# An autoencoder's x turned in 32x32 blocks by VectorE and added in 16 array tiles, decoder in plain fp32

## Chip, cores and metric

One core of one Trainium2 chip runs the kernel. The metric is the device time of one execution in microseconds (us).

## What is computed

```python
h = sigmoid(x @ w + b)      # x 1024x10202, w 10202x32, b 32, all fp32
y = sigmoid(h @ w.T)        # y 1024x10202, fp32
```

x (41.8 MB) is read once and y (41.8 MB) is written once. x holds about one entry of 8.0 in a thousand, the rest is zero; the kernel treats it as dense.

## The kernel before

x and y are cut into 8 row tiles of 128 rows (`TILES`). A row tile of x is loaded in 5 chunks of 2048 columns (1 MB each, the last a little narrower) by SyncE's queue, two row tiles deep in `x_sb`; a row tile of y is stored in the same 5 chunks. A row tile goes through 20 rounds of 512 columns (`round_step`). In a round TensorE transposes four 128x128 blocks of x into a PSUM bank (`turn`, line 398), VectorE copies the bank to `turned` (line 321), and two rounds later (`LAG`) TensorE multiplies the four turned blocks with `w_sb`, each into its own 32 columns of the array and 32 partitions of `sum_ps` (`add_round`, line 404, plain fp32; each such matmul stands in the trace as two passes, each with a weight load of its own). `copy_quarters` (line 332) and `add_quarters` (line 411, a matmul with `same_d`) add the four partial sums and replicate the sum on all four groups of 32 partitions. ScalarE takes the sigmoid with the bias (`encode`, line 252) and VectorE splits h into a rounded and a residual part (line 338), against a stack `w_stack` of w's rounded and residual parts, so that one fp32r matmul of 128 rows gives the logits (`decode`, line 423). ScalarE takes their sigmoid 1024 columns at a time (line 244), from two logit buffers of two PSUM banks each.

On TensorE rounds of one row tile are interleaved with the decoding of the row tile before it, three pairs of banks behind (`BEHIND`); the order is written out for the first two row tiles and then looped. The stack of w is made in these first two row tiles (`fill`, lines 444, 351, 257), after w has been brought into column blocks (`turn_w_blocks`, lines 367, 432, 276). SyncE issues loads and stores in one order; a load of row tile t+2 follows the last transpose of the chunk it overwrites.

Of the kernel before, what the change touches and what calls it, by code (L numbers as in the profile page):

```python
# [5 lines left out]
def rec_autoencoder(nc: bass.Bass, x: bass.AP, w: bass.AP, b: bass.AP, y: bass.AP):  # L6
# [10 lines left out]

    f32 = mybir.dt.float32
    f32r = mybir.dt.float32r
# [5 lines left out]
    P = 128  # L32
    GROUPS = P // D
    TILES = ROWS // P
    BLOCKS = -(-V // P)
    LAST = V - (BLOCKS - 1) * P
    ROUND = 4
    ROUNDS = BLOCKS // ROUND
    CHUNK_ROUNDS = 4
    CHUNK = CHUNK_ROUNDS * ROUND * P  # L40
    CHUNKS = ROUNDS // CHUNK_ROUNDS
    BANK = 512
    PAIR = 2 * BANK
    PAIRS = -(-V // PAIR)
    BEHIND = 3
    LAG = 2
    SPLIT_AT = 4
    H_COPIES = 2
    TURNED = 4
    FILLS = BLOCKS // ROUND  # L50
    HALVES = 2
    FILL_FROM = 6
    assert V > (PAIRS - 1) * PAIR and BLOCKS % (ROUND * CHUNK_ROUNDS) == 0 and ROUNDS == 2 * PAIRS
# [4 lines left out]
    def chunk_cols(c):  # L58
        return slice(c * CHUNK, min(V, (c + 1) * CHUNK))

    def pair_cols(k):
        return slice(k * PAIR, min(V, (k + 1) * PAIR))

    ctx = ExitStack()
    with ctx:  # L65
# [6 lines left out]
        def sem(name):  # L72
            return ctx.enter_context(nc.semaphore(name))

        x_sb = sb("x_sb", [P, 2 * CHUNKS, CHUNK])
        y_sb = sb("y_sb", [P, CHUNKS, CHUNK])
        w_sb = sb("w_sb", [P, BLOCKS, D])
        w_stack = sb("w_stack", [P, BLOCKS * P], f32r)
        turned = sb("turned", [P, TURNED, ROUND * P])
        quarters = sb("quarters", [P, P])  # L80
        h_sb = sb("h_sb", [P, 2, P])
        h_stack = sb("h_stack", [P, 2, P], f32r)
        bias = sb("bias", [P, 1])
        warm = sb("warm", [1, 1])
        ident = sb("ident", [P, P])
# [4 lines left out]
        w_raw = w_sb[:, :, :].rearrange("p (m e) d -> p m (e d)", e=ROUND)  # L90
        w_half_turned = y_sb[:, :, :].rearrange("p a b -> p (a b)")[:, 0:BLOCKS * D].rearrange(
            "k (m q) -> k m q", q=P)

        parts = y_sb[:, :, :].rearrange("p a b -> p (a b)").rearrange("p (c g d) -> p c g d", g=GROUPS, d=D)

        turn_ps = [pb(f"turn_ps{i}", [P, BANK]) for i in range(2)]
        sum_ps = [pb(f"sum_ps{i}", [P, BANK]) for i in range(2)]
        logit_ps = [pb(f"logit_ps{i}", [P, PAIR]) for i in range(2)]


        w_loaded = sem("w_loaded")
        w_padded = sem("w_padded")
        w_half_ready = sem("w_half_ready")
        w_blocks_turned = sem("w_blocks_turned")
        w_blocks_ready = sem("w_blocks_ready")
# [3 lines left out]
        part_rounded = sem("part_rounded")  # L109
        part_left = sem("part_left")  # L110
        parts_copied = sem("parts_copied")
        w_turned = sem("w_turned")
        w_stacked_dve = sem("w_stacked_dve")
        w_stacked_act = sem("w_stacked_act")

        x_loaded = [sem(f"x_loaded{i}") for i in range(2 * CHUNKS)]
        round_turned = sem("round_turned")
        round_copied = sem("round_copied")
        round_summed = sem("round_summed")
        quarters_copied = sem("quarters_copied")  # L120
        sum_ready = sem("sum_ready")
        h_ready = sem("h_ready")
        h_split = sem("h_split")

        logits_ready = sem("logits_ready")
        probs_ready = sem("probs_ready")
        stored = [sem(f"stored{i}") for i in range(CHUNKS)]

        def half(i):
            return slice(i * BLOCKS // HALVES, (i + 1) * BLOCKS // HALVES)  # L130

        def fill_bank(f):
            return logit_ps[f // 2 % 2][:, f % 2 * BANK:(f % 2 + 1) * BANK]

        def fill_stack(f):
            return w_stack[:, f * BANK:(f + 1) * BANK]

        def fills_after(t, r):

            at = ROUNDS * t + r - FILL_FROM - 1  # L140
            return [at, at + 1] if at % 2 == 0 and 0 <= at < FILLS else []


        whole = (ROUNDS - 1) * ROUND * P
        quads = (V - whole) // ROUND
        spread = quads // 16 * 16
        left = V - whole - quads * ROUND
        w_loads = [
            (w_raw[:, 0:ROUNDS - 1, :], w[0:whole, :].rearrange("(m p e) d -> p m (e d)", p=P, e=ROUND)),
            (w_raw[0:spread, ROUNDS - 1, :],  # L150
             w[whole:whole + spread * ROUND, :].rearrange("(p e) d -> p (e d)", e=ROUND)),
            (w_raw[spread:quads, ROUNDS - 1, :],
             w[whole + spread * ROUND:V - left, :].rearrange("(p e) d -> p (e d)", e=ROUND)),
            (w_raw[quads:quads + 1, ROUNDS - 1, 0:left * D],
             w[V - left:V, :].rearrange("(p e) d -> p (e d)", e=left)),
        ]
        W_LOADS = len(w_loads)
        SHARE = BANK // P
        SHARES = ROUNDS // SHARE
# [3 lines left out]
        @block.sync  # L163
        def _(sp):
            def load(t, parity, c):
                cols = chunk_cols(c)
                slot = parity * CHUNKS + c
                sp.dma_start(x_sb[:, slot, 0:cols.stop - cols.start],
                             x_tiles[t, :, cols]).then_inc(x_loaded[slot], 16)

            def store(t, k):

                if k % 2:
                    cols = chunk_cols(k // 2)
                    sp.wait_ge(probs_ready, PAIRS * t + k + 1)
                    sp.dma_start(y_tiles[t, :, cols],
                                 y_sb[:, k // 2, 0:cols.stop - cols.start]).then_inc(stored[k // 2], 16)

            def tile_step(t, parity, loads, stores, late_stores):
                for r in range(ROUNDS):  # L180
                    if loads and r % CHUNK_ROUNDS == CHUNK_ROUNDS - 1:
                        sp.wait_ge(round_turned, ROUNDS * t + r + 1)
                        load(t + 2, parity, r // CHUNK_ROUNDS)
                    if r % 2:
                        k = r // 2
                        if k < BEHIND and late_stores:
                            store(t - 2, PAIRS - BEHIND + k)
                        if k >= BEHIND and stores:
                            store(t - 1, k - BEHIND)

            for n, (to, rows) in enumerate(w_loads):
                if n == 1:
                    sp.wait_ge(w_padded, 1)
                sp.dma_start(to, rows).then_inc(w_loaded, 16)  # L194
            for t in range(2):
                for c in range(CHUNKS):
                    load(t, t, c)
            tile_step(0, 0, True, False, False)
            tile_step(1, 1, True, True, False)
            with sp.Fori(0, (TILES - 4) // 2) as i:  # L200
                for e in range(2):
                    tile_step(2 * i + 2 + e, e, True, True, True)
            for t in range(TILES - 2, TILES):
                tile_step(t, t % 2, False, True, True)
            for k in range(BEHIND):
                store(TILES - 2, PAIRS - BEHIND + k)
            for k in range(PAIRS):
                store(TILES - 1, k)
            for c in range(CHUNKS):
                sp.wait_ge(stored[c], 16 * TILES)  # L210

        @block.gpsimd
        def _(pool):
            steps = [0]

            def step(ins):

                steps[0] += 1
                ins.then_inc(pool_step, 1)
                pool.wait_ge(pool_step, steps[0])  # L220

            nc.gpsimd.memset(w_raw[:, ROUNDS - 1, :], 0.0).then_inc(w_padded, 1)
            step(nc.gpsimd.memset(ident[:, :], 0.0))
            step(nc.gpsimd.affine_select(out=ident[:, :], in_=ident[:, :], compare_op=ALU.not_equal, fill=1.0,
                                         base=0, pattern=[[-1, P]], channel_multiplier=1))
            step(nc.gpsimd.memset(same_d[:, :], 0.0))
            for g in range(GROUPS):
                v = same_d[:, :].rearrange("p (g d) -> p g d", d=D)
                ins = nc.gpsimd.affine_select(out=v, in_=v, compare_op=ALU.not_equal, fill=1.0,
                                              base=-g * D, pattern=[[0, GROUPS], [-1, D]], channel_multiplier=1)  # L230
                if g < GROUPS - 1:
                    step(ins)
            ins.then_inc(consts_ready, 1)

        @block.scalar
        def _(act):
            def decode(t, k, first):
                cols = pair_cols(k)
                n = cols.stop - cols.start
# [19 lines left out]
            def tile_step(t, parity):  # L259

                for k in range(PAIRS):
                    if k == 1:
                        encode(t - 1, parity)
# [259 lines left out]
```

## Time and profile before

| | before |
|---|---|
| median of 3 runs | 235.74 us (235.45 to 235.86) |
| span of the profiled execution, first to last instruction | 234.0 us |
| moved between HBM and SBUF | 85.07 MB |
| PE, DVE, ACT busy | 208.9, 130.6, 100.2 us |
| mean granted TensorE clock | 0.988 of 2.4 GHz |

The profiled execution is shown by its span alone; the 1.7 us between its span and the median are outside the first and the last instruction. PE is TensorE's matmuls and PEld its weight loads, DVE is VectorE, ACT ScalarE, SP SyncE; a q behind a name is that engine's instruction stream as issuer. L404 is line 404 of the kernel. "Mean ns of one" is from an instruction's start to its modelled end, so neighbours overlap.

### The profile page before, as it was taken

How to read it: one execution, taken by the hardware profiler on the slowest of the kernel's cores; microseconds unless marked ns; L12 is line 12 of the kernel's file. 1: busy time of each engine (PE TensorE's matmuls, PEld its weight loads, DVE VectorE, ACT ScalarE, POOL GpSimd, SP SyncE). 2: the span in 40 equal slices, each digit the busy share in tenths (PEclk: the TensorE clock that was granted, in tenths of full speed). 3: DMA queues.
4: the chain of work that ended last, by engine and by line, in shares of the span. 5: the costliest groups of instructions: out<-in, count | busy, mean ns of one | idle time of the engine just before them, and what ended most of it. 6: DMA issues, size and time to landing. Idle time of an engine off the chain costs nothing.

```text
span 234.0 us, 5555 instructions
## 1 busy us (share of the span) xinstructions
PE 208.9 (89%) x2196; PEld 135.0 (58%) x2196; DVE 130.6 (56%) x203; ACT 100.2 (43%) x117; POOL 2.3 (1%) x12
## 2 busy tenths in 40 slices
PE   0286999999999999999999999999999999997830
PEld 0263777776666666666666666666666666664310
DVE  0479777875656556565665656556565666652000
ACT  2066122134345353544444345353544445347960
POOL 3000000000000000000000000000000000000000
PEclk9999999999999999999999999999999999999995
DMA  5999999657999999999999999999998455546997
GB/s 151 373 424 423 422 422 420 277 179 269 380 405 415 417 410 401 421 408 423 422 424 422 422 423 419 422 423 423 423 421 335 200 237 239 242 179 266 413 416 333
DMA packets 12491, 85.07 MB, mean 364 GB/s; under 512 B 1512, under 2 KB 1630, under 8 KB 4286
## 3 DMA queue, kind: packets, MB, share of 16 engines
q1 hardware_dynamic: 12286, 84.89, 89.2%
q8 instruction: 9, 0.15, 0.3%
q10 hardware_dynamic: 192, 0.00, 0.0%
q14 instruction: 4, 0.03, 0.0%
HBM read 43.09 MB, written 41.79 MB: 363 GB/s over the span
## 4 chain that ended last, share of the span: by engine, by line
PE 84%; ACT 4%; DVE 3%; SPq 2%; DMA 2%; issue 1%; ACTq 0%; DVEq 0%
PE turn_ps L398 34%; PE sum_ps L404 24%; PE logit_ps L423 19%; PE logit_ps L444 4%; ACT y_sb L244 4%; PE logit_ps L432 2%; SPq L194 2%; DMA w_sb<-in_L_rec_w_dram 2%; PE sum_ps L411 1%; DVE turned L321 1%; DVE y_sb L361 1%; DVE y_sb L358 1%; DVE y_sb L367 0%; ACTq L65 0%; ACT h_sb L252 0%
## 5 line engine op out<-in xcount | busy, mean ns | idle before, releaser
L321 DVE COPY turned<-turn_ps 128x512 f32<-128x512 f32 x152 | 105.0, 691 | 68.3 <-PE turn_ps L398 68.1
L244 ACT ACTIVATE y_sb<-logit_ps 128x1024 f32<-128x1024 f32 x80 | 80.7, 1021 | 84.0 <-PE logit_ps L423 84.0
L398 PE MATMUL turn_ps<-ident,x_sb 128*128 128x128 f32 (+1 forms) x640 | 100.3, 280 | 3.0 <-DVE turned L321 3.0
L398 PEld LDWEIGHTS turn_ps<-ident,x_sb 128*128 128x128 f32 (+1 forms) x640 | 72.6, 140 | 28.3 <-issue 16.6
L404 PE MATMUL sum_ps<-turned,w_sb 128*32 128x128 f32 (+1 forms) x1280 | 67.9, 285 | 0.0
L423 PE MATMUL logit_ps<-w_stack,h_stack 128*128 128x512 f32 (+1 forms) x160 | 58.1, 445 | 2.9 <-ACT y_sb L244 2.8
L404 PEld LDWEIGHTS sum_ps<-turned,w_sb 128*32 128x32 f32 (+1 forms) x1280 | 25.3, 108 | 26.9 <-issue 26.6
L423 PEld LDWEIGHTS logit_ps<-w_stack,h_stack 128*128 128x128 f32 x160 | 23.9, 188 | 19.9 <-issue 12.3
L257 ACT CAST w_stack<-logit_ps 128x512 fp32r<-128x512 f32 x10 | 5.9, 586 | 19.9 <-PE logit_ps L444 19.9
L432 PE MATMUL logit_ps<-ident,y_sb 128*128 128x128 f32 x20 | 4.3, 387 | 10.3 <-DVE y_sb L367 10.3
L444 PE MATMUL logit_ps<-ident,y_sb 128*128 128x128 f32 x80 | 10.9, 279 | 0.0
L367 DVE STREAM_TRANSPOSE y_sb<-w_sb 128x512 f32<-128x512 f32 x5 | 4.8, 1088 | 9.1 <-DMA w_sb<-in_L_rec_w_dram 9.1
L444 PEld LDWEIGHTS logit_ps<-ident,y_sb 128*128 128x128 f32 x80 | 8.6, 141 | 1.8 <-issue 1.8
L432 PEld LDWEIGHTS logit_ps<-ident,y_sb 128*128 128x128 f32 x20 | 3.2, 199 | 11.1 <-issue 10.2
L351 DVE CAST w_stack<-logit_ps 128x512 fp32r<-128x512 f32 x10 | 6.9, 691 | 2.4 <-PE logit_ps L444 2.4
L252 ACT ACTIVATE h_sb<-sum_ps,bias 128x128 f32<-128x128 f32 x8 | 2.9, 367 | 8.4 <-PE sum_ps L411 8.4
L276 ACT COPY w_sb<-logit_ps 128x512 f32<-128x512 f32 x5 | 2.9, 585 | 8.2 <-PE logit_ps L432 7.9
L324 DVE COPY turned<-turn_ps 128x384 f32<-128x384 f32 x8 | 4.5, 557 | 2.0 <-PE turn_ps L398 2.0
L411 PE MATMUL sum_ps<-quarters,same_d 128*128 128x128 f32 x16 | 3.8, 321 | 0.0
L338 DVE TENSOR_TENSOR h_stack<-h_sb,h_stack 64x128 fp32r<-64x128 f32 x8 | 2.3, 289 | 2.1 <-ACT h_stack L252 1.9
L411 PEld LDWEIGHTS sum_ps<-quarters,same_d 128*128 128x128 f32 x16 | 2.4, 188 | 1.6 <-issue 1.4
L282 ACT COPY y_sb<-y_sb 128x1280 f32<-128x1280 f32 x2 | 2.5, 1260 | 1.5 <-DVE y_sb L361 1.5
(17 smaller groups left out, 18.5 us busy)
## 6 DMA issues: line engine op xcount, KB each, us to landing
x_sb<-in_r_x_dram SPq DMA_DIRECT2D x32, 1024.0 KB, 11.7
out_dram<-y_sb SPq DMA_DIRECT2D x32, 1024.0 KB, 7.8
x_sb<-in_r_x_dram SPq DMA_DIRECT2D x8, 1005.0 KB, 12.5
out_dram<-y_sb SPq DMA_DIRECT2D x8, 1005.0 KB, 8.1
bias<-in_L_rec_b_dram ACTq DMA_DIRECT2D x4, 0.1 KB, 3.3
w_sb<-in_L_rec_w_dram SPq DMA_DIRECT2D x1, 56.0 KB
w_sb<-in_L_rec_w_dram SPq DMA_DIRECT2D x1, 0.5 KB
w_sb<-in_L_rec_w_dram SPq DMA_DIRECT2D x1, 3.0 KB
```

Of the source, the lines that this page charges most:

```text
L194: sp.dma_start(to, rows).then_inc(w_loaded, 16)
L244: nc.scalar.activation(y_sb[:, k // 2, at:at + n], logit_ps[k % 2][:, 0:n], ACT.Sigmoid).then_inc(probs_ready, 1)
L257: nc.scalar.copy(fill_stack(f), fill_bank(f)).then_inc(w_stacked_act, 1)
L321: nc.vector.tensor_copy(turned[:, slot, :], turn_ps[r % 2][:, :]).then_inc(round_copied, 1)
L351: nc.vector.tensor_copy(fill_stack(f), fill_bank(f)).then_inc(w_stacked_dve, 1)
L367: nc.vector.transpose(w_half_turned[:, ms, :].rearrange("k m (q e) -> k m e q", e=ROUND), w_raw[:, ms, :].rearrange("p m (e d) -> p m e d" ...
L398: ins = nc.tensor.transpose(bank[0:n, j * P:(j + 1) * P], x_sb[:, slot, at:at + n], ident[:, :])
L404: ins = nc.tensor.matmul(sum_ps[parity][j * D:(j + 1) * D, 0:P], w_sb[0:n, ROUND * r + j, :], turned[0:n, r % TURNED, j * P:(j + 1) * P], ...
L411: nc.tensor.matmul(sum_ps[parity][:, 0:P], same_d[:, :], quarters[:, :], start=True, stop=True).then_inc(sum_ready, 1)
L423: ins = nc.tensor.matmul(out, h_stack[:, parity, :], w_stack[:, at:at + n], start=True, stop=True)
L432: ins = nc.tensor.transpose(fill_bank(n)[:, j * P:(j + 1) * P], w_half_turned[:, n * SHARE + j, :], ident[:, :])
L444: ins = nc.tensor.transpose(fill_bank(f)[:, j * P:(j + 1) * P], lhs, ident[:, :])
```

## The change

x is worked on in two bands of four row tiles (`BANDS`, `T`). All four row tiles' chunks of one number n are loaded (4 MB), into three such slots (`NX`). VectorE turns each 128x2048 chunk of x in place, in 32x32 blocks, out of SBUF into SBUF. TensorE then adds each run of 32 columns with four matmuls, one for each group g of 32 partitions (32x32 weights, 128 moving columns: 32 rows of each of the four row tiles); run c goes to array columns `q = run % 4`, so that 16 matmuls in succession use 16 tiles of the array, with one PSUM bank for each g. There are 319 runs in a band: 1276 matmuls a band, 2552 in all, in two passes each. For this w is copied to all four partition groups (`w_rep`, through 20 fp32 matmuls and 20 ScalarE copies). The transposes of x on TensorE, VectorE's PSUM copies, the identity, the split of h and the stack of w go.

The decoder multiplies 32 rows of h with 32 rows of w (`w_cols`, made by VectorE) in plain fp32, two matmuls of 512 columns in neighbouring row groups of the array for each step; 10 steps for a row tile, 80 in all, one ScalarE sigmoid of 1024 columns for each. Decoding of band 0 begins when all of band 0 is added, and lies between the adds of band 1; band 1 is decoded at the end. SyncE issues 24 loads ahead of everything, then 16 pairs of a load and a store, then 24 stores. Nothing is looped.

```diff
+    CHUNK = 2048;  T = 4;  NX = 3;  PART = 4096;  BANK = 512   # BANDS 2, CHUNKS 5, LOADS 10, RUNS 64, BUILDS 20
+    STEPS = [(m, a, s) for m in range(PARTS) for s in range(2) for a in ((0, 2) if m < 2 else (0,))]
 @block.sync
+            def load(n, t):
+                slot = n % NX * T + t
+                if t == 0 and n >= NX:
+                    sp.wait_ge(x_added, n - NX + 1)
+                sp.dma_start(x_sb[:, slot, ...], x_tiles[n // CHUNKS * T + t, :, cols]).then_inc(x_loaded[slot], 16)
+            for n in range(CHUNKS + 1):
+                for t in range(T): load(n, t)
+            for n in range(CHUNKS + 1, LOADS):
+                for t in range(T):
+                    load(n, t)
+                    store(done // CHUNKS, done % CHUNKS)   # waits for the steps of its chunk
+                    done += 1
+            for s in range(done, ROWS // P * CHUNKS): store(s // CHUNKS, s % CHUNKS)
 @block.vector
+            def runs(m):
+                nc.vector.transpose(w_runs[0:n, m].rearrange("p i d -> p d i"), w_raw[0:n, m].rearrange("p j d -> p d j"))
+            def columns(m):
+                nc.vector.transpose(w_cols[0:n, m, :].rearrange("k (i j) -> k j i", j=Q), w_raw[0:n, m, :, :])
+            def turn(n, t):
+                nc.vector.transpose(x_sb[:, slot, 0:width], x_sb[:, slot, 0:width]).then_inc(x_turned, 1)
+            def copy_quarters(band):           # four copies of 128x128
+                dve.wait_ge(x_added, CHUNKS * (band + 1))
+            for n in range(LOADS):
+                if n < PARTS: runs(n)
+                for t in range(T):
+                    turn(n, t)
+                    if n == CHUNKS and t == 1: copy_quarters(0)
+                if n == PARTS - 1:
+                    for m in range(PARTS): columns(m)
+            copy_quarters(1)
 @block.tensor
+            def add(n):
+                pe.wait_ge(x_turned, T * (n + 1))
+                for c in range(last):
+                    q = run % G
+                    for g in range(G):
+                        ins = nc.tensor.matmul(
+                            sum_ps[g][q * D:(q + 1) * D, 0:T * Q].rearrange("p (t i) -> p t i", i=Q),
+                            w_rep[g * Q:g * Q + K, run, :],
+                            x_sb[g * Q:g * Q + K, slots, c * Q:(c + 1) * Q],
+                            start=(run < G), stop=(run + G >= ALL_RUNS))
+                ins.then_inc(x_added, 1)
+            def decode(band, t, first, stop):
+                for i in range(first, stop):
+                    m, a, s = STEPS[i]
+                    for e in range(2):
+                        at = slice((a + e) * Q, (a + e + 1) * Q)
+                        ins = nc.tensor.matmul(logit_ps[u % 2][:, e * BANK:(e + 1) * BANK],
+                                               h_sb[at, band, t, :], w_cols[at, m, s * BANK:(s + 1) * BANK])
+            build(0, 8); add(0); build(8, 16); add(1); build(16, BUILDS)
+            for n in range(2, CHUNKS): add(n)
+            add_quarters(0)
+            decode(0, 0, 0, 4); add(CHUNKS); decode(0, 0, 4, N_STEPS)
+            for n in range(CHUNKS + 1, LOADS):
+                ...                            # eight steps of band 0 ahead of each
+                add(n)
+            add_quarters(1)
+            for t in range(T): decode(1, t, 0, N_STEPS)
```

## Rows read from the trace of the kernel before

**Rows 1.** The profile's page: span, busy time of the engines, chain that ended last

```profile
span 234.0 us, 5555 instructions
PE 208.9 (89%) x2196; PEld 135.0 (58%) x2196; DVE 130.6 (56%) x203; ACT 100.2 (43%) x117; POOL 2.3 (1%) x12
PE 84%; ACT 4%; DVE 3%; SPq 2%; DMA 2%; issue 1%; ACTq 0%; DVEq 0%
```

**Rows 2.** Windows: length, busy (count) by engine, granted clock, DMA share, GB/s

```profile
0.00:5.00 5.00, 0.00 (x0) 0.00 (x0) 0.00 (x0) 1.49 (x2) 2.27 (x12) 1.00 0.46 128
5.00:10.00 5.00, 0.00 (x0) 0.00 (x0) 0.95 (x2) 0.00 (x0) 0.00 (x0) 1.00 1.07 344
10.00:40.00 30.00, 26.68 (x281) 19.20 (x281) 24.57 (x34) 11.48 (x15) 0.00 (x0) 1.00 1.01 422
40.00:65.00 25.00, 25.00 (x280) 17.23 (x278) 16.83 (x27) 8.16 (x12) 0.00 (x0) 1.00 0.77 284
65.00:176.00 111.00, 111.00 (x1207) 71.19 (x1205) 66.36 (x107) 49.54 (x56) 0.00 (x0) 1.00 1.01 418
176.00:211.00 35.00, 35.00 (x383) 22.49 (x381) 20.58 (x32) 15.85 (x17) 0.00 (x0) 1.00 0.57 233
211.00:225.00 14.00, 11.08 (x57) 4.92 (x54) 1.35 (x5) 12.50 (x15) 0.00 (x0) 1.00 0.88 364
225.00:234.00 9.00, 0.11 (x1) 0.00 (x0) 0.00 (x0) 1.16 (x2) 0.00 (x0) 0.70 0.87 362
```

**Rows 3.** DMA issues: KB each, median us to landing; and SyncE's first issues in the timeline

```profile
x_sb<-in_r_x_dram SPq DMA_DIRECT2D x32, 1024.0 KB, 11.7
0.80 4.45 SPq L194 DMA_DIRECT2D w_sb<-in_L_rec_w_dram  x4
```

**Rows 4.** Groups of instructions by form: busy us, mean ns of one, idle before

```profile
L321 DVE COPY turned<-turn_ps 128x512 f32<-128x512 f32 x152 | 105.0, 691 | 68.3 <-PE turn_ps L398 68.1
L324 DVE COPY turned<-turn_ps 128x384 f32<-128x384 f32 x8 | 4.5, 557 | 2.0 <-PE turn_ps L398 2.0
L332 DVE COPY quarters<-sum_ps 128x128 f32<-128x128 f32 x8 | 2.2, 281 | 0.9 <-PE sum_ps L404 0.9
L252 ACT ACTIVATE h_sb<-sum_ps,bias 128x128 f32<-128x128 f32 x8 | 2.9, 367 | 8.4 <-PE sum_ps L411 8.4
L244 ACT ACTIVATE y_sb<-logit_ps 128x1024 f32<-128x1024 f32 x72 | 73.0, 1024 | 76.2 <-PE logit_ps L423 76.2
L398 PE MATMUL turn_ps<-ident,x_sb 128*128 128x128 f32 x632 | 99.5, 280 | 3.0 <-DVE turned L321 3.0
```

**Rows 5.** The window of VectorE's five 128x512 transposes of w, line 367

```profile
9.04:14.00 4.96, 4.80 (x5) 1.00 1.01 420
```

**Rows 6.** Timeline of TensorE, 120.4 to 121.4 us: start, length, instructions

```profile
120.46 0.60 PE L398 MATMUL turn_ps<-ident,x_sb 128*128 128x128 f32 x4
120.99 0.42 PE L404 MATMUL sum_ps<-turned,w_sb 128*32 128x128 f32 x8
```

**Rows 7.** Timeline of TensorE, 211.5 to 214 us: two rounds of adds in succession

```profile
212.18 0.65 PE L404 MATMUL sum_ps<-turned,w_sb 128*32 128x128 f32 x16
```

**Rows 8.** Line 404 in windows of 20 ns: PE (in flight), PEld (in flight), clock, DMA

```profile
120.98:121.00 0.02, 0.01 (x3) 0.02 (x3) 1.00 1.95 812
121.00:121.02 0.02, 0.02 (x4) 0.02 (x6) 1.00 0.95 402
```

**Rows 9.** DMA queue that loads instructions, 60 to 108 us: packets, MB, share

```profile
q8 instruction: 4, 0.07, 0.5%
```

**Rows 10.** The same stretch in the windows

```profile
60.00:108.00 48.00, 48.00 (x524) 30.82 (x523) 28.62 (x46) 21.49 (x24) 0.00 (x0) 1.00 1.01 409
```

**Rows 11.** Timeline of ScalarE, from 214 us: sigmoids of logits in succession

```profile
214.94 11.22 ACT L244 ACTIVATE y_sb<-logit_ps 128x1024 f32<-128x1024 f32 x12
```

More of the change, by code:

```diff
@@ L108, in rec_autoencoder @@
         pool_step = sem("pool_step")
[L109 to L119, printed above, removed]
+        x_loaded = [sem(f"x_loaded{i}") for i in range(NX * T)]
@@ L135, in fill_stack @@
[L135 to L147, printed above, removed]
-        w_loads = [
[L149 to L155, printed above, removed]
-        ]
@@ L157, in rec_autoencoder, with build_bank, step_number @@
-        W_LOADS = len(w_loads)
-        SHARE = BANK // P
-        SHARES = ROUNDS // SHARE
+        evacuated = sem("evacuated")
+        stored = [sem(f"stored{k}") for k in range(CHUNKS)]
+        def build_bank(n):
+            return logit_ps[n // 2 % 2][:, n % 2 * BANK:(n % 2 + 1) * BANK]
+        def step_number(band, t, i):
+            return BAND_STEPS * band + 1 + N_STEPS * t + i
+        whole = (V - 2 * PART) // Q
+        spread = whole // 16 * 16
+        tail = V - 2 * PART - whole * Q
@@ L161, in rec_autoencoder @@
+        W_LOADS = [sum(m == part for m, _, _ in w_loads) for part in range(PARTS)]
+        filled = [P, P, 2 * Q]
         block = ctx.enter_context(nc.Block())
@@ L179, in tile_step @@
[L179 to L189, printed above, removed]
@@ new lines, in store @@
+            def store(tile, k):
+                cols = chunk_cols(k)
+                sp.wait_ge(evacuated, step_number(tile // T, tile % T, 0) + chunk_done(k))
+                sp.dma_start(y_tiles[tile, :, cols], y_sb[:, k, 0:cols.stop - cols.start]).then_inc(stored[k], 16)
+            for m, to, rows in w_loads:
+                if m == 2:
+                    sp.wait_ge(w_padded, 1)
+                sp.dma_start(to, rows).then_inc(w_loaded[m], 16)
+            for n in range(CHUNKS + 1):
+                for t in range(T):
+                    load(n, t)
@@ L212, in _ @@
+            done = 0
+            for n in range(CHUNKS + 1, LOADS):
+                for t in range(T):
+                    load(n, t)
+                    store(done // CHUNKS, done % CHUNKS)
+                    done += 1
+            for s in range(done, ROWS // P * CHUNKS):
+                store(s // CHUNKS, s % CHUNKS)
+            for k in range(CHUNKS):
+                sp.wait_ge(stored[k], 16 * (ROWS // P))
         @block.gpsimd
@@ L390, in _ @@
+            for n in range(LOADS):
+                if n < PARTS:
+                    runs(n)
+                for t in range(T):
+                    turn(n, t)
+                    if n == CHUNKS and t == 1:
+                        copy_quarters(0)
+                if n == PARTS - 1:
+                    for m in range(PARTS):
+                        columns(m)
+            copy_quarters(1)
         @block.tensor
         def _(pe):
-            def turn(t, parity, r):
-                bank = turn_ps[r % 2]
-                slot = parity * CHUNKS + r // CHUNK_ROUNDS
-                for j in range(ROUND):
-                    at = (r % CHUNK_ROUNDS * ROUND + j) * P
-                    n = P if (r, j) != (ROUNDS - 1, ROUND - 1) else LAST
-                    ins = nc.tensor.transpose(bank[0:n, j * P:(j + 1) * P], x_sb[:, slot, at:at + n], ident[:, :])
-                ins.then_inc(round_turned, 1)
@@ L414, in decode @@
-            def decode(t, parity, k, free):
-                if k == 0:
-                    pe.wait_ge(h_split, t + 1)
-                if free:
-                    pe.wait_ge(probs_ready, PAIRS * t + k - 1)
-                cols = pair_cols(k)
-                for at in range(cols.start, cols.stop, BANK):
-                    n = min(BANK, cols.stop - at)
-                    out = logit_ps[k % 2][:, at - cols.start:at - cols.start + n]
-                    ins = nc.tensor.matmul(out, h_stack[:, parity, :], w_stack[:, at:at + n], start=True, stop=True)
-                ins.then_inc(logits_ready, 1)
@@ L491, in _, with build @@
-            pe.wait_ge(round_copied, ROUNDS * TILES)
-            for r in range(ROUNDS - LAG, ROUNDS):
-                add_round(last, r)
-            decode(TILES - 2, 1 - last, PAIRS - BEHIND, True)
-            add_quarters(TILES - 1, last)
-            for k in range(PAIRS - BEHIND + 1, PAIRS):
-                decode(TILES - 2, 1 - last, k, True)
-            for k in range(PAIRS):
-                decode(TILES - 1, last, k, True)
+            def build(first, stop):
+                for n in range(first, stop):
+                    m, a, s = n // 8, n // 2 % 4, n % 2
+                    if a == 0 and s == 0:
+                        pe.wait_ge(w_runs_ready, m + 1)
+                    if n >= 4:
+                        pe.wait_ge(w_rep_ready, n - 3)
+                    rows = w_runs[a * Q:(a + 1) * Q, m, s * BUILD_RUNS:(s + 1) * BUILD_RUNS, :]
+                    nc.tensor.matmul(build_bank(n), same_d[a * Q:(a + 1) * Q, :], rows.rearrange("p c d -> p (c d)"),
+                                     start=True, stop=True).then_inc(w_spread, 1)
@@ new lines, in add @@
+            def add(n):
+                band, k = divmod(n, CHUNKS)
+                pe.wait_ge(x_turned, T * (n + 1))
+                if band == 0:
+                    pe.wait_ge(w_rep_ready, min(BUILDS, RUNS // BUILD_RUNS * (k + 1)))
+                if band and k == 0:
+                    pe.wait_ge(quarters_copied, band)
+                slots = slice(n % NX * T, (n % NX + 1) * T)
+                last = min(RUNS, ALL_RUNS - k * RUNS)
+                for c in range(last):
+                    run = k * RUNS + c
+                    K = Q if run < ALL_RUNS - 1 else LAST
+                    q = run % G
+                    for g in range(G):
+                        ins = nc.tensor.matmul(
[4 more added lines that the diff above has]
+                ins.then_inc(x_added, 1)
@@ new lines, in free, with add_quarters @@
+            def free(u):
+                if u >= 2:
+                    pe.wait_ge(evacuated, u - 1)
+            def add_quarters(band):
+                pe.wait_ge(quarters_copied, band + 1)
+                u = BAND_STEPS * band
+                free(u)
+                nc.tensor.matmul(logit_ps[u % 2][:, 0:T * P], same_d[:, :],
+                                 quarters[:, :, :, :].rearrange("p t g i -> p (t g i)"),
+                                 start=True, stop=True).then_inc(sum_ready, 1)
@@ new lines, in _ @@
+            pe.wait_ge(consts_ready, 1)
+            build(0, 8)
+            add(0)
+            build(8, 16)
+            add(1)
+            build(16, BUILDS)
+            for n in range(2, CHUNKS):
+                add(n)
+            pe.wait_ge(w_rep_ready, BUILDS)
+            add_quarters(0)
+            pe.wait_ge(w_cols_ready, PARTS)
+            decode(0, 0, 0, 4)
+            add(CHUNKS)
+            decode(0, 0, 4, N_STEPS)
+            for n in range(CHUNKS + 1, LOADS):
+                at = (n - CHUNKS) * 8
+                for i in range(at, at + 8):
+                    if N_STEPS <= i < T * N_STEPS:
+                        decode(0, i // N_STEPS, i % N_STEPS, i % N_STEPS + 1)
+                add(n)
@@ L503 @@
+            for i in range((LOADS - CHUNKS) * 8, T * N_STEPS):
+                decode(0, i // N_STEPS, i % N_STEPS, i % N_STEPS + 1)
+            add_quarters(1)
+            for t in range(T):
+                decode(1, t, 0, N_STEPS)
 _INS = ['r_x', 'L0_rec_w', 'L0_rec_b']
```

387 lines of the change are left out of this document (100 added, 287 removed).

## Prediction

> **What bounds the kernel now.** I read the page first. TensorE is busy 89% of the span and carries 84% of the chain that ended last [rows 1], which looks like a TensorE bound. The windows say otherwise for most of the time [rows 2]: from 10 to 40 and from 65 to 176 us the DMA share is 1.01 at 418 to 422 GB/s, so the transfers are the bound there, though TensorE shows busy. Elsewhere the rate falls. Against 422 GB/s the stretches lose: first 10 us 3.5 + 0.9, 40 to 65 us 25 x (1 - 284/422) = 8.2, 65 to 176 us 1.1, 176 to 211 us 35 x (1 - 233/422) = 15.7, 211 to 225 us 1.9, last 9 us 1.3: 32.6 us. The 85.07 MB at 422 GB/s take 201.6 us, and both make up the span of 234. From 176 to 211 us the loads are done, and TensorE alone sets the pace of the stores. A change can win only in these 32.6 us, and it loses for each us in which the DMA queue has nothing to do. So I cost the change as: bytes at 422 GB/s, plus stretches without a transfer. One chunk (1.045 MB in the mean) takes 2.48 us.
>
> **The engines' new work.** *VectorE, a turn of 128x2048.* Nothing before turns x on VectorE. The nearest price below is a streamed copy: 691 ns for 512 columns, 557 for 384, so 1.05 ns a column and 155 ns fixed [rows 4], 2.30 us for 2048. The nearest above is the transpose of w: five of 512 columns in 4.80 us [rows 5], 0.96 each, 1.87 ns a column, 3.84 us for 2048. That one scatters its output over steps of 16 bytes, the new one writes what it reads, in place and contiguous. I take 2.30 and keep 3.84. The six transposes of w, scattered as the old ones, cost 1024 x 1.87 = 1.92 us each. Nothing excludes that they cost more, but there are only six.
>
> The Trainium skill (SBUF — State Buffer, § Door 1: The DMA port swizzle) says that an access which leaves its 16-byte line pays a penalty, and steps of 16 bytes leave it each time; Vector Engine (DVE) Microarchitecture Reference, §3.8, has the transpose sustain one element per cycle per lane. By these two the 2.30 would stand; rows 5 show 1.8 times that for a scattered output and can't separate the causes.
>
> *TensorE, an add of one chunk.* It is 64 runs x 4 matmuls in two passes of 128 columns: 512 passes, each with a weight load. A pass of 128 fp32 columns takes (600 - 280)/3 = 107 ns from start to start, 280 being the whole length of the last one [rows 4, 6]. Four matmuls in four column tiles share it: eight passes in 0.42 us, 16 in 0.65 us [rows 6, 7]. If all 16 tiles share it too, a chunk is 16 x 2 x 0.107 = 3.4 us; if only four do, 64 x 2 x 0.107 = 13.7 us. Issue could hold it: in 20 to 40 ns three to four matmuls and six weight loads are in flight [rows 8], some 4 ns an instruction, so the 64 instructions of 16 matmuls need about 0.26 us beside 0.22 of array time, 4.1 us a chunk. And the code has to be loaded: four packets of 0.07 MB in all lie beside 524 + 523 records of TensorE [rows 9, 10], so a packet for each 260 instructions, at a share of 0.5% of 16 engines over 48 us, 0.96 us each. A chunk's 1024 instructions are four packets, 3.9 us if hidden behind each other. I take 5 us for an add, between them, and keep 3.4 and 13.7. The code of about 10,900 TensorE instructions is some 0.7 MB against 0.15 now: 0.55 MB, 1.3 us of DMA time.
>
> *Decoder.* A pass of 512 columns is 4 x 0.107 = 0.43 us, a matmul 0.86. The two of a step lie in different row groups and, I take it, run together: 0.86 us; one after the other 1.72. The sigmoid of a step is 11.22/12 = 0.94 us in succession [rows 11], and with the hand-over between the two buffers I count 0.98 a step. That is 2.0 us a chunk of stores against 2.48 of DMA: hidden while it runs together.
>
> *Gone at no gain of their own:* transposes, PSUM copies, h split, stack. They lay in the stretch bound by TensorE (40 to 65 us, 176 to 211) and in stretches bound by DMA; what they free is in the sum below because the sum is made anew.
>
> **The sum, in order of time.** w comes in rows of 4 KB instead of 512 bytes; its issue was 4.45 us [rows 3]. I let 3.5 us be lost at the start instead of 4.4. Then w (1.3 MB) is in at 6.6 us, and chunk k of x at 6.6 + 2.48k. The 24 loads issued ahead and the first of the pairs end at 68.5. (Slots are free in time: load 13 waits for the first add, done at 24 us, and the queue runs dry only at 36.)
>
> VectorE has the fourth chunk at 16.5 and its turn done at 18.8. From there it is behind the loads: 18 more turns to the second of load group 5, 18 x 2.30 = 41.4, and five transposes of w, 9.6, end at 69.8. TensorE keeps up: 20 builds of 0.86 and five adds of 5 us are 42 us of work. The fifth add starts at 65.2 (when VectorE has two turns still to do) and ends at 70.2. Then come, in a row: four copies of 281 ns to `quarters` (1.1), `add_quarters` (1.1), the sigmoid of h over 512 columns (0.367 + 384 x 0.00083 = 0.7, the slope from 1024 columns in 1.02 [rows 4]), three steps with the first one's matmul ahead of it (4.0), and 1.5 us from issue to the first bytes: the first store flows at 78.6. **Queue empty from 68.5 to 78.6: 10.1 us.** What is behind it: all other loads stand behind this store in SyncE's order.
>
> From there 15 loads and 20 stores take 35 x 2.48 = 86.7 us, to 165.3. TensorE has 40 steps and five adds to place beside them, 64 us; VectorE 15 turns, 35 us. Both are hidden. The last load lands at 152.9 (30th of the 35). Turn 2.3, add 5, then the same row of 1.1 + 1.1 + 0.7 + 4.0 + 1.5: band 1's first store flows at 168.6. **Empty: 3.3 us.** Twenty stores, 49.5, to 218.1; the end as before, 1.3; the code's bytes, 1.3: span 220.7. With the 1.7 us between span and median: **222.4 us**, 5.7% below 235.74. With adds of 3.4 us it is 220.
>
> **Rivals.** (1) *VectorE turns at the old transposes' rate,* 3.84 us. 19 turns in a row ahead of the first decoding cost 1.54 more each, 29.3, one more before band 1, 1.5: 253 us, slower than before. For it: the only transposes in the trace run so [rows 5]. Against: their scattered output. It ends on the other side once a turn takes more than 2.30 + 13.3/20 = 2.97 us.
>
> (2) *An add takes 13.7 us,* since row groups don't share the array's time, or close to it because issue or code loading holds the 1024 instructions. Then the fifth add ends at 18.8 + 5 x 13.7 + 12 builds x 0.86 = 98; five adds and 40 steps, 108 us, become the bound of the second part, and the last add ends near 208 in place of 160: 270 us. Break-even is an add of 9.9 us, 19 ns a pass. For it: in a row of four tiles 27 ns a pass is the densest that lasts [rows 6, 7]. Against: that is four tiles' array time, and within a group the starts are under 7 ns apart [rows 8].
>
> The Trainium skill speaks for this rival: TensorE: Matmul & The Clock Gate, Part 1, states that start-to-start never drops below about 25 ns however small the matmul, which would make 512 x 25 ns = 12.8 us of an add and about 262 us in all. Rows 8 show three passes starting within 20 ns, so over distinct tiles the floor doesn't hold for a burst; whether it does over 1276 matmuls no row tells. The same page (Part 3) gives about 4 ns between starts of distinct tiles, with 16 tiles in use.
>
> (3) *A decoding step takes 1.8 us,* the two row groups one after the other, or the granted clock at 1.2 GHz. In the whole of before it is 2.4 GHz until TensorE has finished, 0.70 only in the last window [rows 2]; the new TensorE pauses in the load phase. Then the second part is 97 us of TensorE, and the last 40 steps, 72 us, outlast the stores' 49.5: 252 us.
>
> (4) *No change:* partial forms of the above that cancel the gain.
>
> **Chances.** Forecast 0.52; rival 1 0.22; rival 2 0.16; rival 3 0.07; no change 0.03. Within 0.2% is what a measurement of this kernel can't tell from no change. Faster 0.52, same 0.03, slower 0.45. The forecast's own range is 217 to 229 (adds of 3.4 to 7 us, a turn up to 2.5). The range that leaves out rival 2 and its like reaches to rival 1: 217 to 256.
>
> **What would show each step.** In the trace after: mean of the in-place transpose near 2300 ns (3840 for rival 1), VectorE nearly without gaps from 19 to 70 us; adds in blocks of 5 us (13.7) with TensorE waiting for VectorE between them; DMA at 422 GB/s save for one gap near 70 us of ten us and one near 166 of three; sigmoids in succession at 0.98 us a step; granted clock 1.0 during adds. I would be wrong if the turn is above 2.97 us, the add above 9.9, or if the loads themselves run slower because VectorE, which reads and writes SBUF, disturbs their writes.

## The result: 353.87 us against 235.72, half as long again

The changed kernel takes 353.87 us in the median of 4 runs (353.12 to 355.09), before 235.72 on the same chip: a ratio of 1.501 (95% interval 1.497 to 1.504). 222.4 was forecast, with a range of 217 to 256; the sign and the size are both missed.

The page after. Columns as on the page of before; PEclk and GB/s are in 40 slices of 8.8 us.

```profile
span 351.9 us, 11275 instructions
PE 257.3 (73%) x5468; PEld 132.4 (38%) x5468; DVE 103.4 (29%) x54; ACT 94.0 (27%) x104; POOL 2.5 (1%) x10
PEclk9996558555555558565655555555555555555555
GB/s 233 427 420 417 166 401 4 243 230 123 361 23 103 4 74 339 71 204 406 425 165 210 414 413 158 125 368 220 76 356 169 2 117 346 311 346 306 351 245 355
q8 instruction: 42, 0.69, 0.8%
L285 PE MATMUL sum_ps<-x_sb,w_rep 32*32 32x128 f32 x5104 | 110.4, 399 | 70.3 <-issue 65.5
L233 DVE STREAM_TRANSPOSE x_sb<-x_sb 128x2048 f32<-128x2048 f32 (+1 forms) x40 | 90.9, 2293 | 114.4 <-DMA x_sb<-in_r_x_dram 114.3
```

Three things stand out. The turn of x costs 2.29 us, as forecast from the copies [rows 4], and not the 3.84 of rows 5; VectorE now waits 114 us for x. The transfers reach 420 GB/s in few slices. And TensorE waits 65.5 us ahead of its adds for "issue", for nothing that the profile shows as a releaser, while the granted clock, 1.00 nearly throughout before [rows 2], is at half for most of the span.

The windows after (length, busy and count by engine, clock, DMA share, GB/s) give the stages: load phase to 120, second part to 280, decoding of band 1 from there.

```profile
20.00:41.00 21.00, 11.57 (x514) 9.01 (x516) 20.53 (x11) 0.00 (x0) 0.00 (x0) 0.70 0.82 341
41.00:120.00 79.00, 55.75 (x2064) 37.77 (x2062) 29.79 (x19) 6.45 (x12) 0.00 (x0) 0.54 0.45 175
172.00:280.00 108.00, 78.70 (x1890) 42.49 (x1890) 25.43 (x15) 23.97 (x25) 0.00 (x0) 0.50 0.60 234
280.00:352.00 72.00, 63.84 (x160) 20.52 (x160) 0.00 (x0) 41.12 (x41) 0.00 (x0) 0.50 0.70 291
```

What an add looks like: TensorE's timeline (start, length, count, idle before). The first row runs beside full loads, the second beside loads that end midway, the third and fourth beside nearly no transfer; then comes the last chunk, again with nearly none from 267.77 on.

```profile
27.80 2.52 PE L285 MATMUL sum_ps<-x_sb,w_rep 32*32 32x128 f32 x128 [2.92 <-issue]
33.99 2.81 PE L285 MATMUL sum_ps<-x_sb,w_rep 32*32 32x128 f32 x128 [3.67 <-issue]
54.81 1.89 PE L285 MATMUL sum_ps<-x_sb,w_rep 32*32 32x128 f32 x128 [1.67 <-issue]
58.54 2.55 PE L285 MATMUL sum_ps<-x_sb,w_rep 32*32 32x128 f32 x128 [1.84 <-issue]
...
267.77 2.82 PE L285 MATMUL sum_ps<-x_sb,w_rep 32*32 32x128 f32 x128 [1.46 <-issue]
271.23 2.82 PE L285 MATMUL sum_ps<-x_sb,w_rep 32*32 32x128 f32 x128 [0.64 <-issue]
274.68 2.17 PE L285 MATMUL sum_ps<-x_sb,w_rep 32*32 32x128 f32 x96 [0.64 <-issue]
```

Inside a chunk the blocks are of exactly 128 passes, that is 128 matmul passes and 128 weight loads, 256 instructions, close to the 260 for each packet of the code queue [rows 9, 10]. They follow each other in 3.46 us where hardly anything else moves (271.23 - 267.77, 274.68 - 271.23), in 6.2 us beside full loads (27.80 to 33.99, at 417 GB/s) and in 5.4 after that (33.99 to 39.36, at 235 GB/s in the mean). The longest single wait is 5.1 us, ahead of the block of 140.43. A chunk is four of them: 14 us in the last one (262.9 to 276.9), 20 in the first (20.3 to 40.8). The windows of two blocks with nearly no transfer, the first at the full clock and the second at half:

```profile
54.81:58.54 3.73, 1.89 (x128) 1.56 (x128) 1.39 (x1) 0.00 (x0) 0.00 (x0) 1.00 0.02 4
271.23:274.68 3.45, 2.82 (x128) 2.13 (x128) 0.00 (x0) 0.00 (x0) 0.00 (x0) 0.50 0.02 5
```

The passes of the first take 1.89 us in place of 2.82, and the next block comes no sooner. So neither the clock nor the array sets the pace of the blocks. The code queue in a window of 0.4 us shows the next block's packet one us after a block began:

```profile
q8 instruction: 1, 0.02, 17.9%
```

This is from 268.8 to 269.2 us. So the packet for the block of 271.23 starts to move while the block of 267.77 is running, and up to 2.4 us lie between it and the first use of what it brings. One block at a time is on its way. Beside full loads the packet starts later: the one ahead of the block of 33.99 starts at 31.5 us, 3.7 after the block of 27.80 began, and 2.5 us again lie between it and its use. The loads lengthen the wait ahead of the packet.

### The profile page after: what moved, and what is told of

Read it like the earlier page. It is cut to its first block, busy times and chain, and to the rows that moved or that the text cites. A ratio compares the mean times of both kernels' runs of the same rounds, so it can differ in the third digit from the quotient of the medians.

```text
span 351.9 us, 11275 instructions
## 1 busy us (share of the span) xinstructions
PE 257.3 (73%) x5468; PEld 132.4 (38%) x5468; DVE 103.4 (29%) x54; ACT 94.0 (27%) x104; POOL 2.5 (1%) x10
## 4 chain that ended last, share of the span: by engine, by line
PE 69%; issue 19%; ACT 5%; DMA 4%; DVE 1%; SPq 1%; POOL 0%; DVEq 0%; ACTq 0%; POOLq 0%
PE logit_ps L313 33%; PE sum_ps L285 31%; ACT y_sb L210 4%; DMA x_sb<-in_r_x_dram 4%; PE logit_ps L267 4%; PE logit_ps L300 1%; DVE x_sb L233 1%; DVE quarters L240 0%; ACT h_sb L199 0%; SPq L140 0%; SPq L151 0%; POOL y_sb L175 0%; DVEq L60 0%; ACTq L208 0%; ACTq L198 0%
## 5 line engine op out<-in xcount | busy, mean ns | idle before, releaser
L285 PE MATMUL sum_ps<-x_sb,w_rep 32*32 32x128 f32 x5104 | 110.4, 399 | 70.3 <-issue 65.5
L313 PE MATMUL logit_ps<-w_cols,h_sb 32*128 32x512 f32 x320 | 122.5, 1106 | 10.0 <-ACT y_sb L210 8.2
L233 DVE STREAM_TRANSPOSE x_sb<-x_sb 128x2048 f32<-128x2048 f32 (+1 forms) x40 | 90.9, 2293 | 114.4 <-DMA x_sb<-in_r_x_dram 114.3
L285 PEld LDWEIGHTS sum_ps<-x_sb,w_rep 32*32 32x32 f32 x5104 | 84.5, 132 | 104.7 <-issue 89.5
L313 PEld LDWEIGHTS logit_ps<-w_cols,h_sb 32*128 32x128 f32 x320 | 38.9, 304 | 88.8 <-ACT y_sb L210 79.4
L267 PE MATMUL logit_ps<-y_sb,same_d 32*128 32x512 f32 x40 | 21.2, 1095 | 6.8 <-DVE y_sb L219 6.8
L193 ACT COPY w_rep<-logit_ps 128x512 f32<-128x512 f32 x20 | 10.7, 593 | 54.3 <-PE logit_ps L267 54.3
L267 PEld LDWEIGHTS logit_ps<-y_sb,same_d 32*128 32x128 f32 x40 | 8.0, 316 | 16.0 <-issue 11.5
L219 DVE STREAM_TRANSPOSE y_sb<-y_sb 128x1024 f32<-128x1024 f32 (+1 forms) x3 | 6.1, 2019 | 4.6 <-DMA y_sb<-in_L_rec_w_dram 4.6
L225 DVE STREAM_TRANSPOSE w_cols<-y_sb 128x1024 f32<-128x1024 f32 (+1 forms) x3 | 5.4, 1885 | 0.0
```

Source lines behind the costliest of these rows:

```text
L193: nc.scalar.copy(w_rep[:, n * BUILD_RUNS:(n + 1) * BUILD_RUNS, :], build_bank(n).rearrange("p (c d) -> p c d", d=D)).then_inc(w_rep_ready, 1)
L219: nc.vector.transpose(w_runs[0:n, m, :, :].rearrange("p i d -> p d i"), w_raw[0:n, m, :, :].rearrange("p j d -> p d j")).then_inc(w_runs_r ...
L225: nc.vector.transpose(w_cols[0:n, m, :].rearrange("k (i j) -> k j i", j=Q), w_raw[0:n, m, :, :]).then_inc(w_cols_ready, 1)
L233: nc.vector.transpose(x_sb[:, slot, 0:width], x_sb[:, slot, 0:width]).then_inc(x_turned, 1)
L267: nc.tensor.matmul(build_bank(n), same_d[a * Q:(a + 1) * Q, :], rows.rearrange("p c d -> p (c d)"), start=True, stop=True).then_inc(w_spre ...
L285: ins = nc.tensor.matmul(sum_ps[g][q * D:(q + 1) * D, 0:T * Q].rearrange("p (t i) -> p t i", i=Q), w_rep[g * Q:g * Q + K, run, :], x_sb[g ...
```

## Experiments

Theories on the 131 us between forecast and result: *code* (TensorE waits for its instructions), *clock and decoder* (half clock makes the decoder's steps slow), *issue* (the adds are slower than 5 us even with the code there), *row groups* (the 16 tiles don't share the array), *order* (loads stand behind a store). Ratios are to runs of before on the same chip.

### 1. Adds whose code is reused

```diff
-                for c in range(last): ...
+                for c in range(G): one(c, ...)
+                with pe.Fori(0, (last - G - tail) // G) as i:
+                    for c in range(G): one(G + c, ...)      # the same 16 matmuls again
+                for c in range(last - tail, last): one(c, ...)
```

> Each chunk's adds are the same in number and form, but the middle ones are a hardware loop over one set of 16 matmuls (the same four runs of x and w again and again, so the sums leave out most runs); TensorE's code shrinks from 42 blocks to about ten. If the gaps between blocks of 128 matmul passes are code loading, they vanish: 512 passes of a chunk come at the 18.8 ns they have inside a block at the lower clock, 9.6 us, or at 12.8 ns, 6.6 us, at the higher one; last add near 190 in place of 276 us, whole time 255 to 285 us. If the gaps have another cause (a wait on ScalarE or VectorE, the array), they stay and the time stays within 345 to 355 us.

Measured: 255.29 us (ratio 1.083, 1.072 to 1.095), 98.6 less than the changed kernel, with the same number of matmuls of the same form; most runs of x are left out of the sums. From the page, then a whole chunk of adds in the timeline, and its window:

```profile
PE 214.3 (85%) x5468; PEld 97.7 (39%) x5468; DVE 102.7 (41%) x54; ACT 93.7 (37%) x104; POOL 2.5 (1%) x10
L285 PE MATMUL sum_ps<-x_sb,w_rep 32*32 32x128 f32 x5104 | 91.1, 322 | 13.2 <-DVE x_sb L233 13.1
q8 instruction: 11, 0.18, 0.3%
34.52 8.26 PE L285 MATMUL sum_ps<-x_sb,w_rep 32*32 32x128 f32 x512
34.50:42.80 8.30, 8.30 (x515) 4.92 (x514) 8.30 (x5) 0.60 (x2) 0.00 (x0) 1.00 1.01 421
```

The 512 passes come in one piece, 16 ns a pass, while the transfers run at 421 GB/s. The code theory is shown: with the code reused the gaps of 128 passes are gone. The loop also reads the same sixteen weights and slices of x again, but no such difference would put the gaps at every 128th pass. The 99.9 us between the two spans (351.9 and 252.0) add up on TensorE: 65.5 us of waits for issue are gone, its busy time is 43.0 us shorter (257.3 to 214.3), with a granted clock of 0.77 in the mean in place of 0.57, and it waits 8.3 us more for VectorE (4.8 to 13.1). So some two thirds of the 98.6 are waits for code, and the rest goes with the higher clock. A price too was missed: the adds take 8.3 us at full clock, up to 9.6 in others, not 5.

### 2. A one-pass decoder

```diff
-                        at = slice((a + e) * Q, (a + e + 1) * Q)
-                                               w_cols[at, m, s * BANK:(s + 1) * BANK], ...)
+                        at = slice(0, filled[m])            # 128 rows, 64 for m == 2
+                                               w_r[at, m, s * BANK:(s + 1) * BANK], ...)  # fp32r, as h_sb
```

A matmul now sums four groups of w's columns, so the logits are other numbers; ScalarE makes the fp32r copy `w_r`.

> The decoder's matmuls are one fp32r pass over all 128 rows of h and w in place of two fp32 passes over 32 rows (this sums four groups of w's columns, so y is not the reference's); ScalarE makes the fp32r copy of w. The adds stay. If small tiles are what keeps the granted clock down, the last 40 steps run at clock 1.0 and at ScalarE's 0.94 to 1.0 us a step, 40 to 50 us in place of 67; second part shorter by up to 40 us, 280 to 310 us in all, with the adds' gaps as before. If the clock stays at 0.5, a pass of 512 columns still takes 0.43 us there and the steps are ScalarE's all the same: then only the clock in the windows tells the two apart.

Measured: 327.37 us (1.389, 1.382 to 1.397), 26.5 less than the changed kernel, short of the 44 at least that I had expected. The adds' code stays, 41 packets. The last 56 us:

```profile
270.00:326.00 56.00, 35.41 (x77) 15.80 (x76) 0.00 (x0) 38.19 (x40) 0.00 (x0) 0.65 0.90 373
```

The clock is 0.65 against 0.50: not the 1.0 of one branch of the expectation, nor the 0.5 of the other. The transfers nearly fill this part (a share of 0.90), and TensorE is busy 35 of 56 us. This run doesn't decide on the clock; number 6 does.

### 3. Both

> Both edits together: the loop of adds and the one-pass decoder. If code loading and the decoder's time at half clock are the whole loss, this comes to the forecast made before the result, raised by adds of 6.6 us in place of 5: 222 to 232 us. If something else also costs (the two bands' order, VectorE), it stays above 240.

Measured: 240.05 us (1.019, 1.016 to 1.022), 15.2 less than number 1. It misses the 222 to 232 of the expectation's first case and stands at the edge of the second, above 240: something else costs too. The windows of the two stretches with few transfers:

```profile
68.00:84.00 16.00, 13.74 (x486) 7.49 (x481) 8.43 (x8) 4.56 (x5) 0.00 (x0) 0.89 0.18 73
172.00:186.00 14.00, 10.97 (x389) 6.01 (x378) 0.88 (x4) 4.69 (x6) 0.00 (x0) 0.94 0.24 93
```

Against 422 GB/s they lose 16 x (1 - 73/422) = 13.2 and 14 x (1 - 93/422) = 10.9 us, where 10.1 and 3.3 were forecast. In both a whole add (64.6 to 74.6, 169.2 to 178.3) lies ahead of the decoding.

### 4. Half the columns

The loop of number 1, its middle matmuls moving 64 columns in place of 128 (half of each run's rows left out).

> As the loop of adds, but its matmuls move only 64 columns (two of the four row tiles) in place of 128. If 16 tiles share the array's time and the pace of 12.8 or 18.8 ns a pass is that of issue and weight loads, it stays within 15% with half the columns. If it is array time, it falls to half.

Measured: 261.19 us, one run, 5.9 more than number 1, for which no cause was looked for. The same chunk as in number 1, in the timeline and in its window:

```profile
37.74 8.85 PE L285 MATMUL sum_ps<-x_sb,w_rep 32*32 32x128 f32 x512
37.70:46.60 8.90, 8.90 (x515) 5.80 (x514) 8.90 (x5) 0.59 (x1) 0.00 (x0) 1.00 1.01 421
```

The timeline names a group by its first form, hence the 128. Half the columns don't shorten the chunk at all, at the same clock: a pass takes 17 ns here and 16 in number 1. So the time that the columns take in the array isn't its bound; the rate at which passes with their weight loads start is. Whether that is the issue of instructions or the weight load itself, this run can't tell. And with 128 columns a pass of 16 ns is below the 27 ns that four tiles take [rows 6, 7]: more than four tiles do share the array.

### 5. More loads ahead of the first store (on number 3)

```diff
-            for n in range(CHUNKS + 1):
+            for n in range(CHUNKS + 3):        # 32 loads ahead of the first store
```

> The loop of adds with the one-pass decoder, and SyncE issues 32 loads ahead of the first store in place of 24. If the 18 us without transfers before the first stores come from loads that stand behind a store in SyncE's order, they go; TensorE's 90 us of adds and steps of the second part then become its bound, so only about 8 us are won: 226 to 233 us, below before's 235.5. If the transfers were missing for another reason (slots not free), it stays at 240.

Measured: 243.96 us (1.036, 1.032 to 1.039), slower than number 3 by 3.9, where 226 to 233 was expected. The expectation fell. The first long gap is gone, but a new wait took its place, in the waits (total us, times, longest) and in the chain:

```profile
ACT y_sb L216 <- DMA out_dram<-y_sb: 29.4, 11, 6.2
91.86 12.35 DMA out_dram<-y_sb
```

The first stores now queue behind eight more loads; ScalarE can't write row tile 1's first chunk until row tile 0's is stored, and TensorE, in order, holds its adds behind that step.

### 6. Full rows in the decoder

```diff
-                        at = slice((a + e) * Q, (a + e + 1) * Q)
+                        at = slice(0, filled[m])            # still fp32, two passes
```

Again a matmul sums four groups of w's columns, so the logits are other numbers.

> The changed kernel, but each decoder matmul reads all 128 rows of h and w in place of 32, still two fp32 passes of 512 columns (the sum takes in four groups, so y is not the reference's). The two matmuls of a step can't share the array any more. If it is the small tiles that keep the clock at 1.2 GHz, the last 40 steps run at 2.4 and take 1.7 to 1.8 us each, as long as now: about 345 to 360 us. If the clock stays low whatever the rows, they take 3.4 us each and the whole 420 to 490 us.

Measured: 368.32 us, one run, 8 above the 345 to 360 expected. 60 us of steady decoding in the changed kernel and the stretch in it without any pause, then the same here:

```profile
283.00:343.00 60.00, 58.37 (x146) 19.27 (x148) 0.00 (x0) 37.29 (x37) 0.00 (x0) 0.50 0.72 297
293.60:343.80 50.20, 50.20 (x124) 16.37 (x124) 0.00 (x0) 31.31 (x31) 0.00 (x0) 0.50 0.77 317
```

```profile
300.00:360.00 60.00, 60.00 (x138) 25.15 (x137) 0.00 (x0) 35.10 (x35) 0.00 (x0) 1.00 0.72 300
```

TensorE is busy without a pause for 50 us in the one and 60 in the other. With 32-row matmuls it is granted 0.50, 1.2 GHz; with 128 rows 1.00, 2.4 GHz. A step takes 60/37 = 1.6 us in the one, 60/35 = 1.7 in the other: the decoder on 32 rows gains from sharing the array what it loses in clock. It also shows that two row groups share it: four passes of 512 columns, by estimate 0.86 us each at 1.2 GHz (twice the 0.43 that four passes in 1.7 us make at 2.4), would take 3.4 us one after the other, and take 1.6.

### 7. The kernel before without its loop

```diff
-            with pe.Fori(0, (TILES - 2) // 2) as i:
+            for i in range((TILES - 2) // 2):
```

> The kernel before with TensorE's hardware loop written out, so that all its code is loaded once and none reused. It issues 256 instructions in 11 to 12 us, a block needs 3.5 to 6 us to arrive: code loading stays hidden, 235 to 237 us. If any straight-line code is costly, it rises by several us.

Measured: 236.08 us (1.001, 0.999 to 1.003). Its code queue, from the page:

```profile
q8 instruction: 17, 0.28, 0.5%
```

That is 17 packets in place of 9, and TensorE waits hardly longer for issue than before: 17.3 us against 16.6 ahead of the weight loads of its transposes, the rest alike. Straight-line code as such costs nothing here; code issued faster than it comes does.

### 8. More loads ahead alone

> The changed kernel with SyncE's 32 loads ahead as the one edit. TensorE is its bound, so the order of the transfers is worth next to nothing: 345 to 354 us. Were the transfers the bound, it would lose 15 us or more.

The edit of number 5 on the changed kernel: 351.34 us, one run, 2.5 below its median and within the 345 to 354 expected. The order of the transfers isn't what bounds it.

### 9. Half of the adds (on number 3)

```diff
-                with pe.Fori(0, (last - G - tail) // G) as i:
+                with pe.Fori(0, (last - G - tail) // G // 2) as i:
```

> As the loop of adds with the one-pass decoder (24 loads ahead), but the loop runs half as often, so that a chunk's adds take about 5 us, the figure that the prediction's sum used, in place of 9 to 10 (over half of the adds are left out). If the rest of that sum holds, the time falls to 222 to 228 us. If something else than the length of the adds makes up the 18 us between 240 and 222, it stays above 232.

Measured: 227.38 us (0.964, 0.959 to 0.969), 12.7 less than number 3 and 5.0 above the forecast. A chunk's adds are 288 passes in 5.4 to 6.1 us here. With the sum's own premises nearly given back the sum nearly holds.

### 10. The kernel before with paired rounds

Not a test of the change. In the kernel before, a switch between 128x128 and 128x32 tiles comes twice a round, each time with 0.17 to 0.20 us without a weight load. The weight loads beside rows 6:

```profile
120.98 0.16 PEld L404 LDWEIGHTS sum_ps<-turned,w_sb 128*32 128x32 f32 x8 [0.17 <-issue]
121.34 0.20 PEld L398 LDWEIGHTS turn_ps<-ident,x_sb 128*128 128x128 f32 x2 [0.20 <-issue]
```

```diff
-                if r >= LAG:
-                    add_round(parity, r - LAG)
-                elif started:
-                    add_round(1 - parity, ROUNDS - LAG + r)
+                for a in (r - LAG - 1, r - LAG) if r % 2 else ():
+                    if a >= 0:
+                        add_round(parity, a)
+                    elif started:
+                        add_round(1 - parity, ROUNDS + a)
```

A wait for h, the same on both sides, is left out of the diff.

> The kernel before with TensorE's order changed alone: the transposes of two rounds, then the adds of two rounds, in place of one and one, so that the array changes between 128x128 and 128x32 tiles half as often. Each change shows as 0.17 to 0.2 us without a weight load. Where transfers are the bound (65 to 176 us) nothing is won; in the stretches that TensorE bounds, 10% of 35 us and of 25 us: 229 to 233 us. If the changes of tile cost nothing, or VectorE's copies then come too late, 235 to 240 us.

Measured: 221.25 us in the median of 5 (0.939, 0.937 to 0.940), faster than both kernels and by three times what I expected. Two rounds in the chain of before, then here:

```profile
207.46 0.44 PE turn_ps L398 x4
207.89 0.35 PE sum_ps L404 x8
208.25 0.59 PE turn_ps L398 x4
208.84 0.35 PE sum_ps L404 x8
209.19 0.66 PE logit_ps L423 x2
209.85 0.44 PE turn_ps L398 x4
```

```profile
101.73 0.88 PE turn_ps L398 x8
102.61 0.57 PE sum_ps L404 x16
103.19 0.66 PE logit_ps L423 x2
103.85 0.87 PE turn_ps L398 x8
```

Two rounds take 2.12 us in place of 2.39, a row tile (ten of them) 21.2 in place of 23.9. Both are under the 24.7 us that a row tile's load and store take at 422 GB/s. As I read it, before, the lag of the first two row tiles was hardly ever caught up, so the loads ended first and the stores then ran at TensorE's pace, at 233 GB/s [rows 2]. The stretch of `fill` and the one behind the loads are now:

```profile
40.00:65.00 25.00, 25.00 (x313) 20.03 (x313) 17.55 (x31) 10.13 (x13) 0.00 (x0) 1.00 0.85 318
165.00:198.00 33.00, 30.76 (x383) 22.94 (x380) 18.95 (x33) 15.31 (x17) 0.00 (x0) 1.00 0.89 369
```

I had counted the saving only where TensorE was seen as the bound; by this reading it was worth something in the transfer-bound stretch too, as slack with which to catch up.

## Why the prediction was wrong

In the order of its steps, and with what the runs give of the 131.5 us between 222.4 and 353.9 (each taken on top of the one before it; in another order the shares differ, the decoder alone gave 26.5):

| step of the prediction | forecast | measured | its share |
|---|---|---|---|
| a turn | 2.30 us | 2.29 | 0 |
| code of an add | four packets of 0.96 us, hidden behind each other | four blocks of 3.5 to 6.2 us, 7.0 at most, one on its way at a time | 98.6 (number 1), about a third of it by the clock |
| a decoding step | 0.98 us | 1.6 to 1.7, at half clock | 15.2 (number 3) |
| issue of an add | 4.1 us, taken as 5 | 8.3 to 10 with the code there | 12.7 (number 9) |
| the rest of the sum | | | 5.0 |

**The step that failed first is the price of code.** I had the right row, a packet for each 260 instructions [rows 9, 10], and the right number of packets (42 now, 0.69 MB). But I took the share of DMA time, 0.96 us a packet, for the time that a block takes to be there, and assumed that packets follow each other at that pace. The runs show a block each 3.5 us at best. In before a block was wanted every 11 to 12 us, so neither could be seen. Rival 2 did name this ("close to it because issue or code loading holds the 1024 instructions") and priced it at 13.7 us for an add, with a break-even of 9.9. The adds of 14 to 20 us are its case, worse than its price, and I had given it 0.16 and left it out of the range.

The Trainium skill (Runtime: NRT & Kernel Launch, § Instruction fetch mechanics) has code come in blocks of 16 KiB, 256 instructions, which the trace bears out to the instruction; it calls the cost of crossing a block mostly hidden. Number 7 agrees and the changed kernel doesn't: 0.64 us of waiting at each block at best, 3.7 beside full loads, 5.1 at most.

**Issue.** Rows 8 show a burst of ten instructions, 4 ns each. A stretch of 512 passes shows 16 ns for a pass and its weight load, 8 ns an instruction. The burst came behind 0.17 us without a weight load. My reading, which no run tests, is that it had been queued in that time: it says how fast a queue empties, not how fast it is filled.

The Trainium skill's floor of about 25 ns between starts (TensorE: Matmul & The Clock Gate, Part 1), cited for rival 2, doesn't hold here: 16 ns over distinct tiles, for 512 passes.

**Clock.** Rival 3's second form, the clock at 1.2 GHz, happened as well. The sum took a decoding step as 0.98 us, ScalarE's pace, and the step took 1.6, TensorE's pace at half clock. I blamed pauses in the load phase. There they do go together: 0.54 in the changed kernel with the gaps, 1.00 in number 1's chunk without them. In the decoder it is another reason: number 6 shows 0.50 without a pause, on 32-row matmuls, and 1.00 on 128-row ones. The rival's first form is false: row groups do run together. That the two would come to the same 1.7 us as two row groups one after the other was luck.

**What held:** the turn; that more than four tiles share the array (by numbers 1 and 4) and that two row groups do (number 6); the transfers as the frame of the sum; the empty stretch near 70 us, which number 3 shows. The rivals were treated as alternatives. Two of the three came true together, and a cost over the break-even in one place moved everything behind it, since band 0 is added before it is decoded.

## To carry to other kernels

Count instructions for each us and not only work: in this kernel a run of 256 straight-line TensorE instructions that lasted less than 3.5 us, or about 6 beside full loads, waited for the code behind it, and many small matmuls get there easily. A rate read from a burst after a wait is no rate for a long run. Where one engine and the transfers are within a few per cent of each other, a saving on the engine can count in all stretches in which it still has lag to catch up, as number 10 suggests.

## Not expected of the hardware

Granted clock follows what the matmuls are, not only whether TensorE is busy: 0.50 with 32x128 tiles, two at a time, over 50 us of unbroken work, against 1.00 with 128x128 over 60 (number 6). Adds on all sixteen 32x32 tiles do get the full clock. In number 1 the last add starts at half clock, behind decoding steps and a wait of 2.9 us, and ends near the full one, without a pause between:

```profile
170.40:175.00 4.60, 4.60 (x231) 3.38 (x237) 0.00 (x0) 0.00 (x0) 0.00 (x0) 0.50 1.01 407
175.00:179.50 4.50, 4.50 (x289) 2.81 (x280) 0.00 (x0) 0.00 (x0) 0.00 (x0) 0.97 0.22 79
```

A pass with its weight load takes 16 to 17 ns whether it moves 64 or 128 columns. A change of tile shape costs TensorE some 0.13 us by an estimate: the paired order has two changes fewer in two rounds, and they take 2.39 - 2.12 = 0.27 us less; what else may lie in that difference wasn't tried.
